# GpSimd's sums of exponentials, taken head by head

**Profile.** How to read it: one execution, slowest core, us unless ns; L and a number is a source line. 1 busy time by engine, 2 the same in 40 slices (tenths; PEclk the granted TensorE clock), 3 DMA queues, 4 the chain that set the end, 5 groups by cost and what they waited for, 6 DMA issues and landing times.

```text
span 544.7 us, 7598 instructions; the slowest of 8 cores (537.2 to 544.7 us)
## 1 busy us (share of the span) xinstructions
PE 499.6 (92%) x2792; PEld 300.3 (55%) x2792; DVE 367.9 (68%) x601; ACT 230.3 (42%) x452; POOL 315.9 (58%) x157
## 2 busy tenths in 40 slices
PE   5889899999799979997998999799979999599997
PEld 4646555555445535553544455445535457188997
DVE  3788695667756756765667567856757774698742
ACT  1355436435345434353344345345425431153560
POOL 2269177967865785786669656965776980300000
PEclk8999999999899989997999799989979999799999
DMA  8400300010201020020002010101010500000001
GB/s 241 132 0 1 97 2 0 2 40 2 51 0 40 1 49 27 14 50 0 39 2 51 0 40 2 39 1 41 2 39 2 231 1 1 1 2 0 20 20 40
DMA packets 11588, 18.03 MB, mean 33 GB/s; under 512 B 4896, under 2 KB 8480, under 8 KB 11040
## 3 DMA queue, kind: packets, MB, share of 16 engines
q1 hardware_dynamic: 10608, 15.90, 9.5%
q10 hardware_dynamic: 944, 1.64, 1.0%
HBM read 12.13 MB, written 1.10 MB: 24 GB/s over the span
## 4 chain that ended last, share of the span: by engine, by line
PE 65%; DVE 16%; DMA 11%; issue 3%; ACT 2%; ACTq 1%; SPq 1%; POOL 1%; DVEq 0%
PE O L655 16%; PE T L620 10%; PE M L414 9%; PE M L458 5%; PE M L483 5%; DVE mxp L1053 5%; DMA rb<-inverse_sums 5%; PE T L508 4%; PE M L508 4%; PE T L625 4%; DVE q_low L1046 3%; DVE VS L1066 3%; DMA mrows<-top 2%; PE T L473 2%; PE T L441 2%
## 5 line engine op out<-in xcount | busy, mean ns | idle before, releaser
L927 POOL TENSOR_TENSOR acc<-acc,Pt 128x1024 f32<-128x1024 f32 x96 | 232.6, 2423 | 102.3 <-ACT Pt L806 93.4
L1053 DVE TENSOR_REDUCE mxp<-M 128x1 f32<-128x512 f32 x256 | 160.6, 681 | 105.3 <-PE M L458 105.0
L806 ACT ACTIVATE Pt<-T 128x512 f32<-128x512 f32 x256 | 136.7, 599 | 186.9 <-PE T L625 185.6
L655 PE MATMUL O<-Pt,Vp 128*64 128x512 f32 x512 | 133.5, 645 | 0.0
L458 PE MATMUL M<-k_high,q_high 64*128 64x512 f32 x256 | 69.7, 457 | 20.4 <-DVE mxp L1053 20.3
L458 PEld LDWEIGHTS M<-k_high,q_high 64*128 64x128 f32 x256 | 32.3, 187 | 78.1 <-DVE mxp L1053 41.5
L655 PEld LDWEIGHTS O<-Pt,Vp 128*64 128x64 f32 x512 | 34.2, 144 | 66.2 <-issue 51.4
L620 PE MATMUL T<-q_high,k_high 64*128 64x512 f32 x256 | 58.8, 415 | 0.0
L625 PE MATMUL T<-mrows,spread 64*128 64x512 f32 x256 | 56.7, 403 | 2.1 <-DMA mrows<-top 1.8
L620 PE MATMUL T<-q_high,k_low 64*128 64x512 f32 x256 | 55.9, 397 | 0.0
L620 PE MATMUL T<-q_low,k_high 64*128 64x512 f32 x256 | 55.9, 397 | 0.0
(11 more groups left out here) (169 smaller groups left out, 734.1 us busy)
## 6 DMA issues: line engine op xcount, KB each, us to landing
Vp<-VS SPq DMA_DIRECT2D x8, 512.0 KB, 3.0
rb<-inverse_sums SPq DMA_DIRECT2D x12, 256.0 KB, 4.2
w_sb<-in_w SPq DMA_DIRECT2D x2, 1024.0 KB, 9.2
xt<-in_x SPq DMA_DIRECT2D x2, 512.0 KB, 5.9
VS<-in_w_mod ACTq DMA_DIRECT2D x1, 1024.0 KB, 13.8
wp<-in_w_pair SPq DMA_DIRECT2D x8, 128.0 KB, 4.0
cos_sin<-in_rope SPq DMA_DIRECT2D x1, 1024.0 KB, 14.0
wo<-in_w_out SPq DMA_DIRECT2D x1, 1024.0 KB, 6.1
```

Source lines behind the costliest of these rows:

```text
L655: mm = pe.matmul(OB[DH * h:DH * h + DH, :], Vp[u][:, k, DH * h:DH * h + DH], Pt[:, (2 * i + h) % P_RING, :], start=(k == 0), stop=(k == NT ...
L806: act.activation(Pt[:, j % P_RING, :], bank[:, :], ACT.Exp, scale=SCALE).then_inc(t_used, 1)
L927: pool.tensor_tensor(sl, Pt[:, before:before + 2, :] if k == 1 else sl, Pt[:, j % P_RING:j % P_RING + 2, :], ALU.add).then_inc(add_done, 1)
L1053: dve.tensor_reduce(mxp[:, part, at, m % 2:m % 2 + 1], filled("max", p, n, h)[:, :], AX.X, ALU.max)\
```

**Starting point.**

| before | |
|---|---|
| time, median of three runs | 551.1 us (547.49 to 551.83) |
| profiled execution: time, span of its slowest core | 546.28 us, 544.7 us |
| busy: TensorE, VectorE, ScalarE, GpSimd | 92%, 68%, 42%, 58% |
| chain that ended last: TensorE, VectorE, DMA, GpSimd | 65%, 16%, 11%, 1% |
| GpSimd's sums, 128x1024, 96 and 16 of them | 232.6 and 38.9 us, 2423 and 2434 ns each |
| ScalarE's idle time before its exponentials, ended by TensorE | 185.6 of 186.9 us |
| TensorE's idle time before the products for the maxima, ended by VectorE's maxima | 20.3 us |

**Computes.**

```python
h = _layernorm(x) * (1 + ca) + sa
q = rope((c_q @ w_up_q.T).reshape(b, s, H, DH).transpose(0, 2, 1, 3))
k = rope((c_kv @ w_up_k.T).reshape(b, s, H, DH).transpose(0, 2, 1, 3))
scores = jnp.einsum('bhqd,bhkd->bhqk', q, k) * scale      # H = 16, DH = 64, s = 1024
attn = jax.nn.softmax(scores, axis=-1)
out = jnp.einsum('bhqk,bhkd->bhqd', attn, v)
x = x + ga * (out @ w_out.T + residual)
h = _layernorm(x) * (1 + cb) + sb
x = x + gb * ffn(h)
```

**Change tried.** GpSimd's addition of a unit, one instruction of 128x1024 over both heads, becomes two of 128x512, one for each head. The first waits for the exponential of head 0 alone, the second for that of head 1. The semaphore add_done is raised once for a unit, by the second. The order of the sums on GpSimd, their sources and their results are the same.

```diff
-                    pool.wait_ge(t_used, T_AT["score", p, j + 1] + 1)
+                    pool.wait_ge(t_used, T_AT["score", p, j] + 1)
                     if k > 1:
                         pool.wait_ge(add_done, ADDS * p + n)
                     elif p > 1:
 
                         pool.wait_ge(t_ready, T_AT["sum", p - 2, 1] + 1)
-                    sl = acc[:, p % 2, :, half * HALF:(half + 1) * HALF]
-                    before = (j - 2) % P_RING
-                    pool.tensor_tensor(sl, Pt[:, before:before + 2, :] if k == 1 else sl,
-                                       Pt[:, j % P_RING:j % P_RING + 2, :], ALU.add).then_inc(add_done, 1)
+                    for h in range(2):
+                        if h:
+                            pool.wait_ge(t_used, T_AT["score", p, j + 1] + 1)
+                        sl = acc[:, p % 2, h, half * HALF:(half + 1) * HALF]
+                        added = pool.tensor_tensor(sl, Pt[:, (j - 2 + h) % P_RING, :] if k == 1 else sl,
+                                                   Pt[:, (j + h) % P_RING, :], ALU.add)
+                    added.then_inc(add_done, 1)
```

**Forecast.** The end was set by a chain through TensorE, VectorE and DMA, where q_low and VS meet GpSimd's sums. Saving 1.3 us in each of six pairs, 8 us, plus 1 us at the last normalisation, gave 542.5 us, range 533 to 552.

**After the run.** The changed kernel takes 527.46 us (median; 524.61 to 529.54) against 549.91 us of the kernel before in the same comparison.

A forecast was written before the change was run, and what follows sets the result against it.

The forecast's parts named there:

- The wait of q_low: VectorE's difference q_low, standing behind GpSimd's running sum: wait to fall from 1.3 us to about 0.6.
- The wait of VS: VectorE's normalisation of VS, standing behind GpSimd's running sum: wait to fall from 1.2 us to 0.6.
- The clock: TensorE's shorter stops behind VS may give back some clock; left out of the forecast, no size given.
- GpSimd's own cost: GpSimd's sums: a unit costs some 0.15 us more than 2.42, within 42% idle time; no cost on the path.
- The last pair: At the last pair's normalisation: 1 us more gained, beyond the 8 us of the six pairs.
- The other side: Unpaused halves block VectorE at q_low and VS: 1.2 us more at both, six pairs, 565 us; slower by over 1%: 0.15.

**Why the prediction was wrong.**

The direction was right, and so was the mechanism in the main, but the size was short by more than half: 542.5 us was forecast, with 533 to 552 as the range, and 527.5 measured. The step that failed is the sum: both waits were sized too small, and the clock that TensorE's shorter stops give back was put at nothing.

**The main cause.** On the path that ends last, VectorE's q_low and its normalisation of VS stood behind GpSimd's running sum of 128x1024 (2.42 us), and TensorE stood still behind VS for 3.08 us and then, in most pairs, ran at a lower clock. With sums of 128x512, q_low takes 1.28 us in place of 2.51 and VS 1.58 in place of 2.41, and TensorE's stop is 1.4 to 1.7 us in the first five pairs. Over these five pairs the chain of work that ended last fell by 21.2 us: 11.8 by the two waits and 9.4 by the clock. That the sums themselves are the cause is shown by a kernel with sums of one column from the third pair on: there q_low and VS took 1.13 and 1.23 us, TensorE's stop was 0.6 to 1.5, and the kernel took 523.2 us. With halves in just the two units in which q_low falls, q_low took 1.28 us and the kernel 0.962 of before.

**The rule behind it.** VectorE's operations on two SBUF inputs and GpSimd's sums shut each other out. q_low takes 1.20 us on the chain where it arrives as a half-sum ends, VS took 3.39 us where it arrived at the beginning of a whole sum, and one half-sum that met q_low took 2.26 us in place of 1.28. The Trainium skill, page SBUF — State Buffer, section "Who interferes with whom", says that a VectorE instruction with two SBUF inputs contends with a GpSimd instruction that reads SBUF, and that whoever comes first keeps the shared ports for its whole instruction while the other fully blocks. The traces agree with it, by the three durations just named. The same section of the Trainium skill says that a reduction never contends on this chip. The traces agree here too: a reduction that one kernel adds took 1219 to 1223 ns in all six pairs, each time while half-sums ran.

**The wait of q_low (forecast 1.3 to 0.6 us): mis-sized.** It was sized by a mean and by half a sum, as if q_low arrived by chance. The mean is of seven, one of which met no sum (1216 ns; the median is 2729), so the wait on the path was 1.5 us. And its place is not chance: TensorE's products set both when the sums start and when q_low does, so it meets the same point in every pair. With half-sums that start when the first head is there, this is the end of one, and the wait was about 0.07 us. With half-sums that wait for both heads, q_low took 1.72 us, and the kernel 0.973 of before against 0.959. So the earlier start, which the forecast gave no value, brought about 1.4%.

**The wait of VS (forecast 1.2 to 0.6 us): mis-sized.** It fell to about 0.35 (1581 ns less the bare 1.23). The transfer that VS waits for lands at varying times, and the length of VS varies with it, 1.92 to 2.67 us in five pairs before. But VS ends when the sum that runs at its arrival has ended, plus its own 1.2 us. So from the end of q_low to the end of VS it was 9.50 us in each of these pairs before, and 8.5 in four of five after (8.83 in the other). Chance comes in where the landing passes the end of a sum, as in the sixth pair: 10.01 us after, 9.17 before. Over the five pairs the two waits gave 11.8 us, 2.4 a pair, where 1.3 were forecast.

**The clock (left out of the forecast): the larger miss.** The forecast named it and gave it nothing. In the third pair the 46 products behind the stop took 10.9 us at a granted clock of 0.70 before and 8.2 at 1.00 after; over five pairs this stretch gave 9.4 of the 21.2 us. A kernel with one reduction of 1.22 us more ahead of VS, its stop at 2.8 to 4.0 us, took 544.8 us: 7.3 us of work, and 1.8 more in VS, cost about 17, and the clock of the pairs fell back to 0.93 in four of five. The rows to size it were in the profile before: after the stop the eight products O took 3.62 us, and 1.94 elsewhere in that pair. What decides whether a stop costs clock stays open: before, 8 of 40 pairs on the eight cores were granted 1.00 behind the same stop.

**GpSimd's own cost (forecast: none on the path).** Held: GpSimd became 16 us busier, and ScalarE's idle time before its exponentials still ends with TensorE (161.9 of 163.0 us). **The last pair (forecast 1 us, for which it named no row)**: the chain behind the five pairs became 4.0 us shorter. 1.8 of it still lies in the sixth q_low, VS and the products behind them. In the other 2.2 the last normalisation in its quarters (mean 1224 to 885 ns) and a difference of 128x512 (mean 1158 to 806 ns) share; how it divides stays open.

**The other side** (the two halves hold VectorE off as one piece) did not come: q_low went in between half-sums that follow each other without a pause, and GpSimd stood for it.

**What to carry to other kernels.**

An instruction that nothing waits for can still be on the path, through the operations of another engine that it holds up. Look for an operation whose duration varies with the same shape (1216 and 2513 ns here), and see what the other engine was running at that time; cutting that engine's instruction shortens the wait, even at a higher total. Where an arrival is set by the kernel's own order, read the wait from its place in the timeline, not from a mean: what counts is when the other engine's instruction ends, more than how long the wait is. And where TensorE runs slower behind a stop, put the clock into the sum, since here it was worth 9.4 us beside 11.8 from the waits.

**What the runs showed of the hardware.**

- TensorE, after running its products almost without a break, was granted 0.70 of its clock over the 10.9 us behind a stop of 3.08 us, and 1.00 behind one of 1.67. The eight products O took 3.55 us on the chain against 1.87, which is close to the ratio of the two levels, 1.2 and 2.4 GHz.
- The length of the stop alone doesn't settle it. Before, the stop was 3.05 to 3.09 us in 40 pairs on eight cores, and the pairs were granted 0.93, 0.97 or, in 8 of them, 1.00. With stops of 1.9 to 2.2 us the clock was 0.93, 0.97 and 1.00 in three pairs of one execution. After the change, with stops of 1.4 to 1.7 us, it was 1.00 in 35 of 40 pairs and 0.96 in five: behind one stop of 1.40 us the eight products O took 3.53.
- An addition of 128x512 on GpSimd takes 1.28 us and one of 128x1024 2.37 (medians), so the second instruction costs about 0.2 us. The longest half-sum was 2.26 us, where q_low went in ahead of it: GpSimd stands for VectorE as VectorE does for it.
- VS was 1.23, 1.24 and 3.39 us long in pairs of one execution, with the same shapes, by the moment at which its transfer landed.
